# Attention: the inverse root of the sums of squares by logarithm and exponential on ScalarE and a refinement on POOL, in place of a power on POOL

## What was changed

ACT takes the logarithm of at_ss and the exponential of -0.5 times that (at_guess, y). POOL forms y*y, times at_ss, minus 3, times y; this is -2 times one Newton step for the inverse root. Queries and keys both carry the factor -2, so the softmax's scale goes from 8 to 2. On POOL the addition of the rotated parts moves between these four operations. One set of ScalarE's tables is loaded by hand at the start of each attention stage. The streams' first blocks are reordered on ACT. The diff, without the declarations:

```diff
             def normal(b, u):
 
                 u = u % 2
-                wait(pool, s_ss, b + 1)
-                wait(pool, s_qn, b - 1)
-                pool.tensor_tensor(rn[:, u, :], ss[:, u, :], minus_half[:, :], ALU.pow).then_inc(s_rn, 1)
+                wait(pool, s_guess, b + 1)
+                wait(pool, s_rn, b)
+                pool.tensor_tensor(fix[:, :], guess[:, u, :], guess[:, u, :], ALU.mult).then_inc(s_yy, 1)
                 if isinstance(b, int) and b == 0:
                     low_part(b + 2, u)
+                elif exists(b + 2):
+                    low_part(b + 2, u)
+                wait(pool, s_yy, b + 1)
+                pool.tensor_tensor(fix[:, :], fix[:, :], ss[:, u, :], ALU.mult).then_inc(s_yys, 1)
+                if not (isinstance(b, int) and b == 0):
+                    wait(pool, s_t1, b + 1)
+                    wait(pool, s_t2, b + 1)
+                    wait(pool, s_Tk, b - 1)
+                    pool.tensor_tensor(qn[:, u, :], t1[:, u, :], t2[:, u, :], ALU.add).then_inc(s_add, 1)
+                wait(pool, s_yys, b + 1)
+                wait(pool, s_qn, b - 1)
+                pool.tensor_tensor(fix[:, :], fix[:, :], three[:, :], ALU.subtract).then_inc(s_less, 1)
+                wait(pool, s_less, b + 1)
+                pool.tensor_tensor(rn[:, u, :], fix[:, :], guess[:, u, :], ALU.mult).then_inc(s_rn, 1)
+                if isinstance(b, int) and b == 0:
                     return
-                if exists(b + 2):
-                    low_part(b + 2, u)
-                wait(pool, s_t1, b + 1)
-                wait(pool, s_t2, b + 1)
-                wait(pool, s_Tk, b - 1)
-                pool.tensor_tensor(qn[:, u, :], t1[:, u, :], t2[:, u, :], ALU.add).then_inc(s_add, 1)
                 wait(pool, s_rn, b + 1)
                 wait(pool, s_add, b + 1)
                 qv = qn[:, u, :].rearrange("p (g d) -> p g d", g=16)
...
+            def inverse_root(b, u):
+                wait(act, s_ss, b + 1)
+                act.activation(log[:, :], ss[:, u % 2, :], ACT.Ln).then_inc(s_log, 1)
+                wait(act, s_log, b + 1)
+                wait(act, s_rn, b - 1)
+                act.activation(guess[:, u % 2, :], log[:, :], ACT.Exp, scale=-0.5).then_inc(s_guess, 1)
...
-                act.activation(pr[r][:, :, :], sm[r][:, :, :], ACT.Exp, scale=8.0).then_inc(s_P[r], 1)
+                act.activation(pr[r][:, :, :], sm[r][:, :, :], ACT.Exp, scale=2.0).then_inc(s_P[r], 1)
...
+            act.preload_act_table_set("natural_log_exp_and_others")
             act.wait_ge(s_one, 2)
             act.wait_ge(s_zero, 1)
-            for b in range(3):
-                copy_qk(b, b)
-                copy_v(b, b)
-                square(b, b)
+            copy_qk(0, 0)
+            copy_v(0, 0)
+            square(0, 0)
+            copy_qk(1, 1)
+            inverse_root(0, 0)
+            copy_v(1, 1)
+            square(1, 1)
+            copy_qk(2, 2)
+            inverse_root(1, 1)
+            copy_v(2, 2)
+            square(2, 2)
             copy_qkT(0)
...
                         if not after_group(i, u):
                             copy_v(b + 3, u + 3)
+                    if exists(b + 2):
+                        inverse_root(b + 2, u)
                     copy_pT(b, LO)
```

More of the change, by code:

```diff
@@ L917, in attention_phase @@
         tcos, tsin = r.tcos[:, layer, :, :], r.tsin[:, layer, :, :]
-        minus_half = kit.sb("minus_half", [N, 16])
+        three = kit.sb("three", [N, 16])
         h_high, h_low = kit.sb("h_high", [D, 2, N], F32R), kit.sb("h_low", [D, 2, N], F32R)
@@ L922, in attention_phase @@
         ss, rn = kit.sb("ss", [N, 2, 16]), kit.sb("rn", [N, 2, 16])
+        log, guess, fix = kit.sb("log", [N, 16]), kit.sb("guess", [N, 2, 16]), kit.sb("fix", [N, 16])
         t1, t2 = kit.sb("t1", [N, 2, 2 * INNER]), kit.sb("t2", [N, 2, 2 * INNER])
@@ L940, in attention_phase @@
         s_zero, s_one = kit.sem("zero"), kit.sem("one")
-        (s_hh, s_h, s_qk, s_v, s_raw, s_vc, s_sq, s_sum, s_ss, s_t1, s_t2, s_rn, s_add, s_qn, s_Tq, s_Tk, s_Tqc, s_Tkc, s_oT,
-         s_oTc, s_wo, s_xl) = (kit.sem(n) for n in (
-             "hh", "h", "qk", "v", "raw", "vc", "sq", "sum", "ss", "t1", "t2", "rn", "add", "qn", "Tq", "Tk", "Tqc", "Tkc", "oT",
+        (s_hh, s_h, s_qk, s_v, s_raw, s_vc, s_sq, s_sum, s_ss, s_log, s_guess, s_yy, s_yys, s_less, s_t1, s_t2, s_rn, s_add, s_qn, s_Tq, s_Tk,
+         s_Tqc, s_Tkc, s_oT, s_oTc, s_wo, s_xl) = (kit.sem(n) for n in (
+             "hh", "h", "qk", "v", "raw", "vc", "sq", "sum", "ss", "log", "guess", "yy", "yys", "less", "t1", "t2", "rn", "add", "qn", "Tq", "Tk", "Tqc", "Tkc", "oT",
              "oTc", "wo", "xl"))
@@ L981, in _ @@
             low_part(1, 1)
-            pool.memset(minus_half[:, :], -0.5).then_inc(s_one, 1)
+            pool.memset(three[:, :], 3.0).then_inc(s_one, 1)
             pool.memset(vaug[:, :, :, DH:DH + 1], 1.0).then_inc(s_one, 1)
```

## The program it belongs to

```python
def l2norm(t):
    return t / jnp.clip(jnp.linalg.norm(t, axis=-1, keepdims=True), 1e-12)
...
q = l2norm(q) * qs
k = l2norm(k) * ksc
q, k = rotary_xpos(q, k)
o = local_attention(q, k, v)        # scores times 8, masked, softmax
```

## The kernel as it stood

| | before |
|---|---|
| device time, median of 3 | 1384.2 us (1379.57 to 1384.46) |
| profiled execution | 1382.68 us, span 1380.9 us |
| busy over the span | PE 1054.3, PEld 818.5, DVE 966.0, ACT 641.9, POOL 906.4 us |
| busy from 600 to 700 us (in the first attention stage) | PE 91.86, PEld 72.80, DVE 91.89, ACT 67.34, POOL 91.92 us, granted clock 1.00 |
| L965, the power on POOL | 64 times, 242.4 us, 3787 ns each; POOL idle before it 58.1 us, 55.6 of them until DVE's at_ss of L1211 |

### Profiler output for the unedited kernel

The page is one execution under the profiler, slowest core; times in us unless marked ns, Lnnn a source line. Parts: engine busy times, 40 slices in busy tenths (PEclk is TensorE's granted clock), DMA queues, the critical chain, the costliest instruction groups (busy, mean ns, idle before and its releaser), DMA issues. The chain is left out here.

```text
span 1380.9 us, 21125 instructions
## 1 busy us (share of the span) xinstructions
PE 1054.3 (76%) x5601; PEld 818.5 (59%) x5601; DVE 966.0 (70%) x2946; ACT 641.9 (46%) x1121; POOL 906.4 (66%) x618
## 2 busy tenths in 40 slices
PE   5664009995666658999999986996899999987787
PEld 3321009995555546777777764665777777775554
DVE  5997007775444448999899982666999898985465
ACT  2332003442222227667667662435767676673332
POOL 2777763444777748898989870216989889992210
PEclk9555558998555559999999996998999999999899
DMA  9941117773222200000000000000000000000001
GB/s 269 257 128 51 52 43 210 249 246 111 52 53 52 52 18 1 1 0 0 0 0 0 0 1 1 1 0 1 1 1 0 0 0 0 0 0 1 9 23 30
DMA packets 82608, 66.08 MB, mean 48 GB/s; under 512 B 21395, under 2 KB 69757, under 8 KB 82557
## 3 DMA queue, kind: packets, MB, share of 16 engines
q1 hardware_dynamic: 74220, 48.49, 12.4%
q0 software_dynamic: 8192, 16.76, 4.5%
q10 hardware_dynamic: 144, 0.25, 0.1%
HBM read 33.84 MB, written 31.65 MB: 47 GB/s over the span
## 5 line engine op out<-in xcount | busy, mean ns | idle before, releaser
L965 POOL TENSOR_TENSOR at_rn<-at_ss,at_minus_half 128x16 f32<-128x16 f32 x64 | 242.4, 3787 | 58.1 <-DVE at_ss L1211 55.6
L288 POOL DMA_INDIRECT xbuf<-ds_x1tok,ds_dest x128 | 129.1, 1008 | 69.7 <-issue 41.2
L780 POOL DMA_INDIRECT rc_rows<-obuf,r_ix x128 | 123.1, 961 | 49.2 <-issue 38.7
L974 POOL TENSOR_TENSOR at_qn<-at_t 128x1024 f32<-128x1024 f32 x62 | 148.6, 2396 | 0.0
L1033 PE MATMUL at_p_s<-at_kT,at_qT 128*128 128x256 f32 x512 | 137.7, 392 | 8.3 <-ACT at_kT L1143 4.8
L978 POOL TENSOR_TENSOR at_qn<-at_qn,at_rn 128x1024 f32<-128x1024 f32 x62 | 136.0, 2193 | 8.9
L1149 ACT ACTIVATE at_pr<-at_sm 128x512 f32<-128x512 f32 x128 | 80.7, 630 | 125.1 <-DVE at_sm L1247 124.0
L1050 PEld LDWEIGHTS at_p_o<-at_vaug,at_prT 128*128 128x128 f32 x1024 | 129.4, 192 | 14.0 <-ACT at_prT L1154 9.2
L1050 PE MATMUL at_p_o<-at_vaug,at_prT 128*128 128x65 f32 x1024 | 129.9, 270 | 7.4 <-ACT at_prT L1154 4.1
L1240 DVE CUSTOM_DVE_ANT_0 at_sm<-at_p_s,r_mask 128x128 f32<-128x128 f32 x512 | 117.3, 283 | 23.0 <-issue 22.7
L887 ACT ACTIVATE rc_hr<-rc_p_w,r_bias 128x32 f32<-128x32 f32 x128 | 36.8, 287 | 139.5 <-PE rc_p_w L870 139.5
(11 more groups left out here) (217 smaller groups left out, 2715.3 us busy)
## 6 DMA issues: line engine op xcount, KB each, us to landing
xbuf<-ds_zero SPq DMA_DIRECT2D x5, 2048.0 KB, 16.6
ex_xe<-xbuf SPq DMA_DIRECT2D x32, 320.0 KB, 3.1
obuf<-ex_oe SPq DMA_DIRECT2D x32, 320.0 KB, 2.3
ex_we<-in_L_ffn_w SPq DMA_DIRECT2D x96, 64.0 KB, 2.6
ds_xtok<-in_x SPq DMA_DIRECT2D x4, 512.0 KB, 6.2
xbuf<-ds_x1tok,ds_dest POOLq DMA_INDIRECT x128
r_xc<-in_x SPq DMA_DIRECT2D x4, 512.0 KB
rc_rows<-obuf,r_ix POOLq DMA_INDIRECT x128, 2.5
```

Of the source, the lines that this page charges most:

```text
L288: pool.indirect_dma_start(xbuf, bass.IndirectOffsetOnAxis(ap=dest[:, b, k:k + 1], axis=0), x1tok[:, b, :], None, bounds_check=SLOTS - 1, o ...
L780: pool.indirect_dma_start(rows[:, u, k, :], None, obuf, bass.IndirectOffsetOnAxis(ap=r.ix[:, c, k:k + 1], axis=0)).then_inc(s_g[u], 16)
L965: pool.tensor_tensor(rn[:, u, :], ss[:, u, :], minus_half[:, :], ALU.pow).then_inc(s_rn, 1)
L974: pool.tensor_tensor(qn[:, u, :], t1[:, u, :], t2[:, u, :], ALU.add).then_inc(s_add, 1)
```

## Timing with the edit

The edit cost 3.8% of the run time.

The changed kernel takes 1432.62 us (median of 6 runs, 1430.03 to 1439.42) where the kernel before takes 1383.9 us: a ratio of 1.0379 over the runs, 95% interval 1.0354 to 1.0403 (the two medians alone give 1.0352). It is slower by about 49 us. The profiled execution is the longest of the six, 1439.42 us; its span is 1437.6 us. The granted clock from 600 to 700 us is 1.00, as before.

The account below looks back on a forecast made before the run. With PE, DVE and POOL each about 92% busy, the order of waits decides. Two blocks losing about 0.4 us and one copy 0.8 make about 1.6 us in each of 16 groups, 25 us together: 1408 us, between 1374 and 1424.

Parts of the forecast that it names:

- The 3.8 us that POOL saves do not shorten a block: Attention blocks: POOL loses 3.8 us of work but cannot move up; its addition needs rotations ending 2.4 us after the maximum.
- The two engines exclude each other, for DVE's copy into the rounded input and its maximum on the sums: Tight blocks: DVE's copy into at_h_high and maximum on at_ss end within 0.1 us of a long POOL instruction's end.
- The copy into the rounded input waits for the multiplication instead of the addition, 0.8 us later: DVE's next copy into at_h_high waits for POOL's multiplication, ending about 7.8 us after the maximum; copy about 0.8 us later.
- The maximum gets 0.46 us back: DVE's maximum on at_ss, behind the delayed copy into at_h_high, gets 0.46 us back.
- Two activations of 0.29 us on ScalarE in front of copies that PE needs: ScalarE, attention stages: two added activations, nearest row 0.29 us, about 0.6 us with hand-over, ahead of copies PE waits for.
- Small operations of 0.15 us on POOL: POOL, attention stages: four added operations of 128x16, estimated at 0.15 us each plus hand-overs.
- The other side, that the copy slips in ahead of the multiplication and blocks shorten to 9.0 us: Copy slips between POOL's small operations; tight blocks shorten from 9.4 to 9.0 us, kernel about 1372 us; faster given 0.17.

## Afterwards

### Why the prediction was right in direction and wrong in size

The change made the kernel slower by 49 us, ratio 1.0379 (1.0354 to 1.0403); 25 us were forecast, 1408 us with a range to 1424, and the time came out above the range. The main cause is POOL's new order beside DVE's. POOL's 2.35 us addition of the rotated queries and keys now starts earlier and is running when DVE wants to subtract the row maxima of the second four heads. In 60 of 64 blocks that subtraction waits for the addition and takes 1.8 to 2.5 us instead of 0.69, with the exponential and PE behind it. In all 128 subtractions together DVE is busy 84 us longer (173.4 against 89.3), and PE's wait for the exponentials rose from 7.4 to 60.8 us. The same order puts two small steps between the addition and the multiplication, which then starts 1.0 us after the addition instead of 0.14. With the addition made to start after the subtraction the kernel took 1420.3 us; with the two small steps also moved ahead of the addition it took 1389.3 us, all operations of the change still in it; with the steps moved ahead but no wait for the subtraction, 1449.8 us. So POOL's order is shown as the cause. How the 49 us divide between the held subtraction and the small steps is not shown: making the addition wait also starts it later.

In the list, a tight block is one of the three in a group of four that took about 9.4 us before; the long block is the fourth, with the output projection.

- *The 3.8 us that POOL saves do not shorten a block.* Right. POOL's busy time fell by 133 us and the kernel got slower. The addition started 2.8 us after the end of the maximum on the sums of squares, where 2.4 were forecast: 0.4 us after the rotations it needs, right behind POOL's own small steps.
- *The two engines exclude each other, for DVE's copy into the rounded input and its maximum on the sums.* Too narrow, and this is the step that failed. The subtraction, which reads both its inputs from SBUF, is held the same way, and the forecast put that at nothing. It measured 2.1 us in tight blocks and 1.82 in long ones, against 0.69. In the long block this goes straight into the time: from the maximum's end to the end of the subtraction it took 5.7 us instead of 4.3, with 1.1 of it from the held subtraction and 0.3 from the sine products, and to the end of the next maximum 12.8 instead of 11.6. The copy there was short (0.22). The kernel before did show the pair, with POOL as the one that waits. There the subtraction started first, in the power's last 0.3 us; POOL's short subtraction behind the power took 0.71 us beside it, 0.40 at its quickest, and in four blocks the addition itself, started 0.25 us behind DVE's subtraction, took 2.66 us instead of 2.38. So the power kept the addition behind the subtraction, and without it the addition came first. The forecast moved the addition forward by 2 us in its sum and did not ask which DVE instructions stood there.
- *The copy into the rounded input waits for the multiplication instead of the addition, 0.8 us later.* The new partner is right, the size too small. In a tight block after the change the multiplication ended at 652.61 us and the copy at 652.69, 8.2 us after the maximum's end; before it was 7.0. These 1.2 us, less the 0.46 that the maximum gives back, are the 0.7 us that a tight block lost; forecast were 0.4 for two of the three and 0.8 for the copy ahead of the long one. The terms as forecast add up to 7.7 us for the multiplication's end, not 7.8; it came after 8.1. The addition started 0.4 us later than forecast, the small steps took 1.0 us instead of 0.6, and the multiplication 1.90 instead of 2.31, so that luck cancelled one error of about 0.4.
- *The maximum gets 0.46 us back.* Right: 0.17 us after, 0.63 in three blocks of four before. It is part of why a tight block lost 0.7 us and not 1.4.
- *Two activations of 0.29 us on ScalarE in front of copies that PE needs.* They take 0.22 us each. Added alone to the kernel before they left it at 1383.6 us, ratio 1.0019 (0.9993 to 1.0044). POOL's new order alone, with no activation, took 1431.9 us.
- *Small operations of 0.15 us on POOL.* They take 0.22 us when undisturbed, but up to 0.72 beside the sine products. The first of the two behind the addition takes 0.66 and ends at 650.32, beside the held subtraction's 650.25: there POOL waits for DVE. With the hand-overs this makes 1.0 us between the two long instructions, 0.9 with the addition behind the subtraction.
- *The other side, that the copy slips in ahead of the multiplication and blocks shorten to 9.0 us.* It did not happen in the tight blocks, where the copy took 0.83 to 1.13 us and ended with the multiplication. The 9.0 us run from start to start of the maximum; from end to end that block took 9.4 us before, like the others.

Four blocks, read from one subtraction of the first heads to the one four blocks on, took 39.83 us before (642.38 to 682.21) and 43.23 after (642.50 to 685.73). These 3.4 us times 16 groups are 54 us, close to the 56.7 by which the two profiled spans differ (1380.9 and 1437.6); the medians differ by 49, as the profiled execution after was the longest of its six. The forecast had 1.6 us a group.

The Trainium skill, in "SBUF — State Buffer", section "Who interferes with whom", says that a VectorE instruction with two SBUF inputs contends with a GpSimd instruction that reads SBUF, and that the one issued first makes the other wait. The traces agree: started 0.05 us behind the addition the subtraction took 2.85 us, started 0.09 us ahead of it 0.69.

### What to carry to other kernels

Before a long instruction is taken off POOL, look at what DVE runs in that stretch, and at what POOL will run there instead: an instruction that moves forward brings its collisions with it. Where two engines exclude each other, place the long instructions of one beside those of the other that do not collide, even by an added wait: here a later start of one addition made the changed kernel 12 us faster (1432.6 to 1420.3), and together with two small steps moved ahead of it 43 us (1389.3). Count small dependent steps by where they stand: between the addition and the multiplication they opened a gap of 0.9 to 1.0 us in a block. But moving them is safe only if the order of the long ones is kept: moved ahead without the wait for the subtraction, they made the kernel slower still (1449.8).

### What the runs showed of the hardware

POOL's power on 128x16 elements, 3.8 us long, did not hold DVE up: before the change the two sine products, which read both inputs from SBUF, ran inside it at their usual 1.25 us (676.42 to 677.67, the power from 675.36 to 679.18). An addition of 128x1024, 2.35 us, held the subtraction, which also reads two inputs from SBUF, until its end. So the length of a POOL instruction alone does not say what it blocks. The Trainium skill, in "SBUF — State Buffer", section "SBUF: two separate sides", has the first of the two keep the shared ports for the whole instruction; the addition's row agrees (the subtraction ended 0.56 us after it, a little less than its own 0.69), while the power's row, where two-input products ran to their end inside it, does not.

DVE's sum of squares over each head, with one input in SBUF, kept its 1.20 to 1.22 us in every block of both kernels; before the change it ran beside POOL's multiplication (673.41 to 674.62, the multiplication from 672.94 to 675.25). The waiting also goes the other way: started 0.09 us behind the subtraction, POOL's addition took 2.83 us instead of 2.35.
